# Nodes in 50 blocks of 125, with the block numbers rotated and the edge lists reloaded from doubled copies

## What was changed

The block size becomes the largest divisor of 6250 up to 128, that is 125, and there are 50 blocks, all full. The items are 831 + 49 = 880, so there are as many units and chunks as before. Each of the three edge lists is copied twice, one copy behind the other, into memory. A new part, `turn_lists`, counts the tiles before each block, takes as first block the one with the largest surplus of tiles before it over its share, counts the edges before it, and loads the lists again from that edge on. The graph is then built with node numbers counted from that block, modulo 6250; the attention pass, which gathers from the original features, keeps the original source numbers, and the softmax pass renumbers `src_tile` for the passes behind it. Node rows are read in and written out at the row where each block begins. Node tables have 6250 rows, and transfers of a block have 125 rows. The item passes are not edited otherwise.

```diff
-        self.blocks = -(-nodes // P)
-        self.tail = nodes - (self.blocks - 1) * P
+        self.size = max(n for n in range(1, P + 1) if nodes % n == 0)
+        self.blocks = nodes // self.size
...
+def edge_pieces(g):
+    G, whole = g.groups, (g.groups - 1) * P * P
+    full, rest = (g.edges // P) % P, g.edges % P
+    return [(lambda t: t[:, 0:G - 1, :], 0, whole, lambda f: f.rearrange("(g r c) -> r g c", r=P, c=P)),
+            (lambda t: t[0:full, G - 1, :], whole, full * P, lambda f: f.rearrange("(r c) -> r c", c=P)),
+            (lambda t: t[full:full + 1, G - 1, 0:rest], whole + full * P, rest, lambda f: f.rearrange("(r c) -> r c", r=1))]
...
+def turn_lists(nc, g, K):
+    G, NB, T = g.groups, g.blocks, g.whole_tiles
+    with ExitStack() as ctx:
+        M = Memory(nc, ctx, K, "turn")
+        rows = edge_rows(g, K)
+        dst_f, less = (M.within(K.acc, j * G * P, [P, G, P]) for j in range(2))
+        number = M.sb("number", [P, NB, 1])
+        before = M.sb("before", [P, NB, G])
+        tiles_before = M.sb("tiles_before", [P, NB])
+        score, rows_f = M.sb("score", [P, NB]), M.sb("rows_f", [P, 2, NB])
+        best, less_sum = M.sb("best", [P, 1]), M.sb("less_sum", [P, 1])
+        first_edge = M.sb("first_edge", [1, 1], I32)
+        chain, numbered, tiles_counted, totals = (M.sem(n) for n in ("chain", "numbered", "tiles_counted", "totals"))
+        less_counted, edges_before, edge_known, reloaded = (M.sem(n) for n in ("less", "edges_before", "edge_known", "reloaded"))
+        block = ctx.enter_context(nc.Block())
+        @block.gpsimd
+        def _(pool):
+            nc.gpsimd.iota(number[:, :, :], [[1, NB]], base=0, channel_multiplier=0,
+                           allow_small_or_imprecise_dtypes=True).then_inc(numbered, 1)
+        @block.tensor
+        def _(pe):
+            pe.wait_ge(tiles_counted, 1)
+            nc.tensor.matmul(K.bank[0][:, 0:NB], K.ones[:, :], tiles_before[:, :], start=True, stop=True).then_inc(totals, 1)
+            pe.wait_ge(less_counted, 1)
+            nc.tensor.matmul(K.bank[1][:, 0:1], K.ones[:, :], less_sum[:, :], start=True, stop=True).then_inc(edges_before, 1)
+        @block.vector
+        def _(dve):
+            link = [0]
+            def chained(ins):
+                link[0] += 1
+                ins.then_inc(chain, 1)
+                dve.wait_ge(chain, link[0])
+            chained(nc.vector.tensor_copy(dst_f[:, :, :], rows[0][:, :, :]))
+            dve.wait_ge(numbered, 1)
+            nc.vector.tensor_scalar(score[:, :], number[:, :, 0], float(-T), None, ALU.mult)
+            chained(nc.vector.tensor_scalar(rows_f[:, 0, :], number[:, :, 0], float(g.size), None, ALU.mult))
+            chained(nc.vector.tensor_tensor(before[:, :, :], bcast(dst_f[:, :, P - 1], 1, NB),
+                                            rows_f[:, 0, :].unsqueeze(2).broadcast_to([P, NB, G]), ALU.is_lt))
+            nc.vector.tensor_reduce(tiles_before[:, :], before[:, :, :], AX.X, ALU.add).then_inc(tiles_counted, 1)
+            dve.wait_ge(totals, 1)
+            chained(nc.vector.scalar_tensor_tensor(score[:, :], K.bank[0][:, 0:NB], float(NB), score[:, :], ALU.mult, ALU.add))
+            chained(nc.vector.tensor_reduce(best[:, :], score[:, :], AX.X, ALU.max))
+            chained(nc.vector.tensor_scalar(score[:, :], score[:, :], best[:, :], None, ALU.is_ge))
+            chained(nc.vector.tensor_tensor(score[:, :], score[:, :], rows_f[:, 0, :], ALU.mult))
+            chained(nc.vector.tensor_reduce(K.base[:, :], score[:, :], AX.X, ALU.max))
+            chained(nc.vector.tensor_scalar(less[:, :, :], dst_f[:, :, :], K.base[:, :], None, ALU.is_lt))
+            nc.vector.tensor_reduce(less_sum[:, :], less.rearrange("p g c -> p (g c)"), AX.X, ALU.add).then_inc(less_counted, 1)
+            chained(nc.vector.tensor_scalar(rows_f[:, 0, :], rows_f[:, 0, :], K.base[:, :], None, ALU.add))
+            chained(nc.vector.tensor_scalar(rows_f[:, 1, :], rows_f[:, 0, :], float(g.nodes), float(g.nodes), ALU.is_ge, ALU.mult))
+            chained(nc.vector.tensor_tensor(K.first_row[:, :], rows_f[0:1, 0, :], rows_f[0:1, 1, :], ALU.subtract))
+            dve.wait_ge(edges_before, 1)
+            nc.vector.tensor_copy(first_edge[:, :], K.bank[1][0:1, 0:1]).then_inc(edge_known, 1)
+        def reload(eng, engine, lists):
+            eng.wait_ge(edge_known, 1)
+            eng.wait_ge(K.twice_filled, 6 * 16)
+            first = nc.values_load_multi_w_load_instructions(
+                first_edge[0:1, 0:1], engines=(engine,), min_val=0, max_val=g.edges,
+                skip_runtime_bounds_check_because="it counts edges")[1][0]
+            for a in lists:
+                for part, start, count, shaped in edge_pieces(g):
+                    eng.dma_start(part(rows[a]), shaped(K.twice[a][bass.ds(first + start, count)])).then_inc(reloaded, 16)
+        @block.sync
+        def _(sp):
+            reload(sp, mybir.EngineType.SP, (0, 2))
+            sp.wait_ge(reloaded, 9 * 16)
+        @block.scalar
+        def _(act):
+            reload(act, mybir.EngineType.Activation, (1,))
...
-        arrays = [dst_f, src_f, end_f, start_f, src_f, rel_f]
+        arrays = [dst_f, src_f, end_f, start_f, own_f, rel_f]
         by_item = 4
-        def load_nodes(eng, first, last):
-            with eng.Fori(first, last) as b:
-                eng.dma_start(K.x[:, bass.ds(b, 1), :].rearrange("p a d -> p (a d)"),
-                              x[bass.ds(b * P, P), :]).then_inc(K.x_loaded, 16)
+        def load_nodes(eng, engine, first, last):
+            for b in range(first, last):
+                if (b - first) % 5 == 0:
+                    row = nc.values_load_multi_w_load_instructions(
+                        K.first_row[0:1, b:b + 5], engines=(engine,), min_val=0, max_val=g.nodes - g.size,
+                        skip_runtime_bounds_check_because="blocks begin within the nodes")[1]
+                eng.dma_start(K.x[0:g.size, b, :], x[bass.ds(row[(b - first) % 5], g.size), :]).then_inc(K.x_loaded, 16)
...
+            nc.vector.tensor_scalar(wraps[:, 0, :], flat(dst_f), K.base[:, :], float(g.nodes), ALU.is_lt, ALU.mult)
+            chained(nc.vector.tensor_scalar(wraps[:, 1, :], own_f.rearrange("p g c -> p (g c)"), K.base[:, :], float(g.nodes),
+                                            ALU.is_lt, ALU.mult))
+            nc.vector.scalar_tensor_tensor(flat(dst_f), flat(dst_f), K.base[:, :], wraps[:, 0, :], ALU.subtract, ALU.add)
+            chained(nc.vector.scalar_tensor_tensor(flat(src_f), own_f.rearrange("p g c -> p (g c)"), K.base[:, :],
+                                                   wraps[:, 1, :], ALU.subtract, ALU.add))
...
-            for into, rows in zip(row_bytes, (src_f, rel_f)):
+            for into, rows in zip(row_bytes, (src_f, rel_f, own_f)):
...
+            for twice, n in zip(K.twice, ("dst", "src", "edge_type_8")):
+                for start in (0, g.edges):
+                    act.dma_start(twice[start:start + g.edges].rearrange("(a b) -> a b", a=g.size),
+                                  W[n].rearrange("(a b) -> a b", a=g.size)).then_inc(K.twice_filled, 16)
...
+            nc.vector.memset(K.x[:, :, :], 0.0)
...
-        node_u = M.sb("node_u", [P, 2, CHUNK, TOPMOST + 3, HEADS])
+        node_u = M.within(K.ring, TILE_RING * ROW1, [P, 2 * CHUNK * (TOPMOST + 3) * HEADS]).rearrange(
+            "p (a k j h) -> p a k j h", a=2, k=CHUNK, h=HEADS)
...
+            tiles = g.tile_units * UNIT
+            wraps = K.member[:, 0:2, :, :].rearrange("p a k d -> p (a k d)")[:, 0:tiles]
+            nc.vector.tensor_scalar(wraps, K.src_tile[:, :], K.base[:, :], float(g.nodes), ALU.is_lt, ALU.mult).then_inc(relabel, 1)
+            dve.wait_ge(relabel, 1)
+            nc.vector.scalar_tensor_tensor(K.src_tile[:, :], K.src_tile[:, :], K.base[:, :], wraps, ALU.subtract, ALU.add)
...
-                    sp.dma_start(table[bass.ds(u.at(P), P), :], rows[:, u.s % 2, :]).then_inc(stored[u.s % 2], 16)
+                    sp.dma_start(table[bass.ds(u.at(g.size), g.size), :], rows[0:g.size, u.s % 2, :]).then_inc(stored[u.s % 2], 16)
...
-                    n = g.tail if isinstance(u.i, int) and u.at() == N - 1 else P
-                    sp.dma_start(table[bass.ds(u.at(P), n), :], fresh[0:n, u.s, :]).then_inc(row_stored[u.s], 16)
+                    row = nc.values_load_multi_w_load_instructions(
+                        K.first_row[0:1, bass.ds(u.at(), 1)], engines=(mybir.EngineType.SP,), min_val=0, max_val=g.nodes - g.size,
+                        skip_runtime_bounds_check_because="blocks begin within the nodes")[1][0]
+                    sp.dma_start(table[bass.ds(row, g.size), :], fresh[0:g.size, u.s, :]).then_inc(row_stored[u.s], 16)
...
+            lambda: turn_lists(nc, g, K),
...
-            lambda: attention_items(nc, g, K, W["x"], row_lists[0]),
+            lambda: attention_items(nc, g, K, W["x"], row_lists[2]),
```

(71 more changed lines are left out.)

## The computation

```python
x = ln(x + ln0(x + segment_sum(sigmoid(q[dst]*k[src]/sqrt(128)) * v[src], dst) @ Wo.T))    # attention
x = ln(x + ln1(segment_sum(softmax_by_dst(leaky(a_s[src] + a_d[dst])) * h[src], dst) + x @ skip_W))  # 4 heads
x = ln(x + ln2(relu(relu(((1+eta)*x + segment_sum(x[src], dst)) @ W1.T) @ W2.T)) + x)      # GIN
h = relu(x @ SW1 + segment_sum((x @ W1[r])[edge_type, src], dst) + x)                      # 8 relations
x = ln(x + h @ SW2 + segment_sum((h @ W2[r])[edge_type, src], dst))
```

## Baseline

| | us |
|---|---|
| Median of 3 runs | 6193.31 (6189.03 to 6194.15) |
| Profiled execution, its own time | 6185.05 |
| Its span | 6183.2 |
| GpSimd busy | 4174.2 (68%) |
| VectorE busy | 3280.4 (53%) |
| TensorE busy | 3168.1 (51%) |
| ScalarE busy | 1261.4 (20%) |

### Profiler output for the unedited kernel

How to read it: one execution, slowest core, us unless ns; L and a number is a source line. 1 busy time by engine, 2 the same in 40 slices (tenths; PEclk the granted TensorE clock), 3 DMA queues, 4 the chain that set the end, 5 groups by cost and what they waited for, 6 DMA issues and landing times. The chain is left out here.

```text
span 6183.2 us, 115373 instructions
## 1 busy us (share of the span) xinstructions
PE 3168.1 (51%) x16357; PEld 2621.3 (42%) x16358; DVE 3280.4 (53%) x10402; ACT 1261.4 (20%) x4830; POOL 4174.2 (68%) x4611
## 2 busy tenths in 40 slices
PE   4666666774555555124444449544444484444441
PEld 3665656534544544113333335333333343333331
DVE  5666666646777777753333337433333343333335
ACT  1444444434545545200000005100000020000000
POOL 3777777547777777257777773677777617777772
PEclk8778788656555655555555558655555585555555
DMA  2222222112222222112222223222222242222221
GB/s 65 53 54 53 54 54 54 34 28 56 56 56 56 56 56 56 29 47 54 55 55 54 54 53 126 87 54 54 54 54 55 58 167 55 54 54 54 54 53 41
DMA packets 233567, 358.50 MB, mean 58 GB/s; under 512 B 109905, under 2 KB 153956, under 8 KB 233060
## 3 DMA queue, kind: packets, MB, share of 16 engines
q0 software_dynamic: 131584, 273.35, 17.6%
q1 hardware_dynamic: 85484, 75.38, 3.6%
q10 hardware_dynamic: 15992, 4.80, 0.4%
HBM read 291.07 MB, written 62.12 MB: 57 GB/s over the span
## 5 line engine op out<-in xcount | busy, mean ns | idle before, releaser
L1082 PE MATMUL bank<-ring,member 128*128 x5280 | 1350.7, 436 | 1921.6 <-SPq L805 1310.7
L1082 PEld LDWEIGHTS bank<-ring,member 128*128 128x128 f32 x5280 | 1162.3, 324 | 2109.6 <-issue 2109.6
L825 POOL DMA_INDIRECT ring<-rel_table,rel_tile x1608 | 1546.9, 962 | 649.6 <-issue 453.4
L1027 DVE TENSOR_TENSOR acc<-acc,bank 128x128 f32 x2640 | 757.8, 287 | 1833.3 <-PE bank L1082 1523.0
L1172 POOL DMA_INDIRECT ring<-soft_table,src_row x880 | 854.9, 971 | 282.1 <-issue 264.5
L825 POOL DMA_INDIRECT ring<-in_x,src_tile x820 | 793.3, 967 | 254.2 <-issue 246.9
L825 POOL DMA_INDIRECT ring<-gin_table,src_tile x804 | 775.1, 964 | 250.3 <-issue 227.2
L1298 PE MATMUL bank<-ring,member 128*128 128x132 f32 x1760 | 422.9, 425 | 180.6 <-DVE ring L1401 139.5
L858 DVE TENSOR_TENSOR member<-col,node 128x512 f32<-128x512 f32 x660 | 456.5, 692 | 47.0 <-issue 46.3
L1298 PEld LDWEIGHTS bank<-ring,member 128*128 128x128 f32 x1760 | 387.2, 324 | 196.7 <-DVE ring L1401 164.0
L988 PE MATMUL bank<-own,attn_member_t 128*128 x1760 | 325.5, 342 | 261.7 <-SPq L805 231.4
(11 more groups left out here) (270 smaller groups left out, 4366.6 us busy)
## 6 DMA issues: line engine op xcount, KB each, us to landing
ring<-rel_table ACTq DMA_DIRECT2D x4096, 0.5 KB
ring<-rel_table SPq DMA_DIRECT2D x3072, 0.5 KB
ring<-gin_table ACTq DMA_DIRECT2D x2048, 0.5 KB
ring<-rel_table,rel_tile POOLq DMA_INDIRECT x1608
rel_table<-gin_nodes_rows SPq DMA_DIRECT2D x49, 512.0 KB, 2.6
rel_table<-rel_nodes_rows SPq DMA_DIRECT2D x49, 512.0 KB, 2.6
ring<-in_x SPq DMA_DIRECT2D x1536, 0.5 KB
ring<-gin_table SPq DMA_DIRECT2D x1536, 0.5 KB
```

Source lines behind the costliest of these rows:

```text
L825: pool.indirect_dma_start(out=K.ring[:, tile_slot(at), 0:D], out_offset=None, in_=table, in_offset=bass.IndirectOffsetOnAxis(ap=index[:, a ...
L1027: nc.vector.tensor_tensor(into, into, banks[u.s % 2][:, k * P:(k + 1) * P], ALU.add).then_inc(added, 1)
L1082: last = nc.tensor.matmul(banks[u.s % 2][:, k * P:(k + 1) * P], K.member[:, u.s, k, :], at_slot(K, slot[k], D), start=True, stop=True)
```

## A guess before measuring

GpSimd's nearly unbroken gathers were taken to set the item passes, untouched by the change. Added work of 14.6 + 16 + 5 + 8 + 1.4 = 45 us gave 6238 us, range 6215 to 6264 us.

## Timing with the edit

The edit cost 3.6% of the run time.

The kernel got slower: 6409.69 us (6408.17 to 6415.13, 4 runs) against 6191.17 us (6183.19 to 6194.15, 4 runs) of the kernel before on the same chip. The ratio is 1.0357, with a 95% interval of 1.034 to 1.0373. The profiled execution has a span of 6406.3 us, 223.1 us over that of before.

A forecast was written before the change was run, and what follows sets the result against it.

The forecast's parts named there:

- The step that failed: In the node passes, stores of 125 rows were expected to take as long as those of 128, adding no time.
- the chain of gathers: In the item passes, GpSimd's gathers, about 1.28 us each, set the length; the change removes nothing from them.
- The extra block: In the five node passes, a fiftieth block adds 14 us in sum, bounded at 16.4 us.
- the query rows: Work on these rows, counted beside the fiftieth block of the node passes, adds 0.6 us.
- The head: Before the first gather, where nothing overlaps, a new part adds 16 us and the graph's construction about 5 us.
- The building of the graph: Before the first gather, six more wide operations in the graph's construction add about 5 us.
- The tighter ring bound and the rotation: In the item passes, gathers wait for one item unit more: some 5 us in attention, 8 us in all.
- The relabelling in the softmax pass: Renumbering the source numbers in the softmax pass adds 1 or 2 us, counted as 1.4.
- The way to the other side: In the item passes, rotated order releases gathers earlier, reaching about 6190 us at best; faster by over 0.2%: chance 0.02.

## Looking back

### Why the prediction was wrong

**The main cause: the stores of a block of 125 rows run on 5 of the 16 DMA engines.** In the two node passes that write the relation tables a block stores 125 rows of 4 KB. In place of 8 rows on each of 16 engines, 25 rows go to each of 5. In the relation pass the DMA share of the stretch of stores was 31.1% (5/16 is 31.3%) in place of 48.7%, with 5 completion packets a store where there had been 16. Over the 219 us of that stretch the 6054 rows of 4 KB took 0.311 x 16 x 219/6054 = 0.18 us each, so a store takes an engine 25 x 0.18 = 4.5 us, and a block comes every 4.51 us in the relation pass where it came every 2.66 us. A row took longer too: before it was 0.487 x 16 x 126/6144 = 0.16 us, at which 25 rows would take 4.0 us. The median row is the same, 158 and 159 ns, but 10% of the rows took over 170 ns where 0.2% had. The new addresses are not the reason, since at the old ones, with the stores cut into 125 and 3 rows, a row also took 0.306 x 16 x 227/6060 = 0.18 us; what is stays open. The two passes, the GIN and the relation node pass, grew by 76.9 and 96.0 us of the 223.1 us in the span. With the same stores cut into 112 and 13 rows, nothing else altered, the changed kernel took 6243.7 us in place of 6409.7; cut into 124 and 1 it took 6486.2 us; and the kernel before the change, with nothing new but its stores cut into 125 and 3 rows, took 6376.8 us against 6189.7 us. The number of engines follows the row count at every cut that was run, in completion packets a store: 16 for 128 rows, 5 for 125, and for the stores in two pieces the sums 29 (16 + 13) for 112 and 13, 5 (4 + 1) for 124 and 1, and 8 (5 + 3) for 125 and 3. In each of these it divides the row count of its piece; what picks it, no run shows.

**The step that failed** is the one sentence that the stores of 125 rows would take as long as those of 128. It was put without a row behind it and so put at nothing a term that measured 166 us, what the changed kernel gets back when only these stores are cut into 112 and 13 rows. The direction, slower, was forecast, but from the other terms. With the number of engines known, the rows of before give a warning. In the relation pass the stretch of 145 us had a DMA share of 0.44, that is the work of 16 x 0.44 = 7.04 engines, and in the GIN pass 187 us at 0.34, 5.44 engines. On 5 engines, with rows as fast as before, the estimate is 145 x 7.04/5 = 204 us and 187 x 5.44/5 = 203 us at least, so both had to grow. The trace of before also had ScalarE waiting 24.6 us for its own stores in the relation pass: the store was at the edge of the critical path before.

**That the change takes nothing off the chain of gathers** was right. GpSimd's gathers set the item passes before and after; their number is the same and their pace nearly so. The attention gathers of after:

```profile
L939 POOL DMA_INDIRECT ring<-in_x,src_tile x820 | 794.8, 969 | 256.0 <-issue 248.1 <-PE bank L1113 7.8
```

They were 967 ns each with 254.2 us idle, and are 969 ns with 256.0 us.

**The extra block** was forecast at 14 us, and 0.6 for the query rows. With the relation stores cut into 112 and 13 rows the five node passes took 3.7, 4.5, 4.7, 4.2 and 2.4 us more than before the change, 19.5 us in all. That is the block and also what comes with it, so this term was too small by about 5 us, and even the 16.4 us, the length of the five stretches of before (804.2 us) divided by 49 and taken as a bound, was passed.

**The head** was forecast at 21 us and took 25.4 more. The new part, `turn_lists`, was well sized, 17.1 us from its first instruction to that of the next part, against 16:

```profile
43.16 0.65 DVE L427 CAST acc<-ring 128x896 f32<-128x896 int32 x1 [2.12 <-PEq L2074]
...
48.19 1.08 DVE L443 TENSOR_REDUCE turn_less_sum<-acc 128x1 f32<-128x896 f32 x1
...
50.02 0.15 DVE L449 CAST turn_first_edge<-bank 1x1 int32<-1x1 f32 x1
50.67 2.97 SPq L459 DMA_DIRECT2D ring<-twice  x6
...
60.22 0.18 POOL L526 IOTA prep_limit<- 128x49 f32 x1 [16.89 <-POOLq L2074]
```

The chain of VectorE takes 7 us of it and the reload of the lists some 9. The building of the graph and the query rows took 4.6 us more together, as forecast (5 and 0.6). What was left out are the 3.7 us by which the parts ahead of it took longer: SyncE issued the last load of the weights at 22.88 us in place of 18.76, and their first use moved from 25.4 to 29.6 us. ScalarE issues the copies to the doubled lists in the same time (from 0.73 to 6.06 us), which is the likely reason; it was not tried apart.

**The tighter ring bound and the rotation** were forecast at 8 us. The five item passes took 13.6 us more in the changed kernel, 7.6 of them in the first relation pass, and with the stores cut into 112 and 13 rows, the item passes untouched, 6.0 us more, 1.9 in that pass. So the size of the term holds roughly. The reason given for it, gathers that wait for sums, hardly shows: the idle time put down to TensorE before the attention gathers went from 7.3 to 7.8 us, where 5 us were forecast for that pass, which took 3.4 us more. Where the rest comes from is open, and the bound and the order of the blocks were not run apart.

**The relabelling in the softmax pass** was forecast at 1.4 us. The softmax gathers took 1.1 us less, and the gap ahead of them grew by 4.1 us, most of it the extra block. The two operations of the relabelling take 0.65 and 1.09 us on VectorE, and the first softmax gather starts 0.73 us after the first of them, beside the second, as it started 0.69 us after VectorE's first operation before the change:

```profile
1349.08 0.12 DVE L1435 MEMSET soft_crest<- 128x68 f32 x1 [9.82 <-PEq L1948]
1349.77 7.14 POOL L1172 DMA_INDIRECT ring<-soft_table,src_row  x1 [14.18 <-SPq L1092]
...
1382.01 0.65 DVE L1552 TENSOR_SCALAR member<-src_tile,base 128x832 f32<-128x832 int32 x1 [10.62 <-PEq L2074]
1382.70 1.09 DVE L1554 SCALAR_TENSOR_TENSOR src_tile<-src_tile,base,member 128x832 int32<-128x832 int32 x1
1382.74 0.98 POOL L1287 DMA_INDIRECT ring<-soft_table,src_row  x1 [15.01 <-SPq L1206]
```

So the relabelling did not show as a term of its own.

**The way to the other side**, a gain from the rotated order, was put at about 6190 us with all of the 7.3 us of waiting back in each of five passes and the head at next to nothing. That does not add up: 6238 - 36.5 - 21 = 6180.5 us. No gain of this kind showed, so it changes nothing in the outcome.

All other terms together were forecast at 45 us, and with the relation stores cut into 112 and 13 rows the kernel is 6243.7 - 6189.7 = 54 us slower than before. The predicted 6238 us is close to that kernel, not to the one that was measured, and part of the closeness is luck: the extra block and the head came out some 5 and 4 us above their terms, the item passes and the relabelling 2 and 1 us below.

### What to carry to other kernels

A block size is also the row count of every transfer of a block, and in these runs that count decided how many DMA engines moved it: 128 or 112 rows used 16, 125 used 5 and 124 used 4. Before such a change, multiply the DMA share of each stretch by 16 and compare with the engines that are left; where the product is larger, cut the transfer so that nearly all rows go in a count that was measured on 16 engines, here 112 or 128, and read the small packets a store of the new cut from its trace. A table written with small rows can hide the same fault: the attention node pass stores 125 rows of 544 bytes, also with 5 small packets a store in place of 16 (250 for 50 stores), and its copies still came every 3.27 us as before, since TensorE was busy for 171.39 of 184.00 us there.

### What was not expected of the hardware

- The number of engines could be read here without any per-engine view: small packets a store (16, 5, 29, 5, 8 for 128, 125, 112 + 13, 124 + 1 and 125 + 3 rows; a sum over both pieces), and the DMA share when the stores are the limit (31.1% for 125 rows, 24.9% and 25.4% for 124 and 1, where 5/16 is 31.3% and 4/16 is 25.0%).
- One row fewer was worse, not better: 124 rows in one piece with 1 behind took 76.5 us more than 125 in one.
- The average time of a row of 4 KB on an engine is not fixed, though the median is 158 to 159 ns in every stretch: 0.16 us with 128 rows in one store, 0.18 us with 125, and 0.617 x 16 x 130/6106 = 0.21 us with 112 and 13. The difference lies in the rows that take over 170 ns, 0.2%, 10% and 37% of them in the relation pass; no run here shows what makes them.
- The second issue on the queue cost little: the relation pass with 112 and 13 rows had its copies every 2.69 us, where one store of 128 rows had 2.66 us, though ScalarE waited 55.7 us for its stores in place of 24.6.
- TensorE's granted clock over the relation node pass fell from 0.95 to 0.86 when it waited for the stores, and its busy time there rose from 133.83 to 159.16 us for one more block. It is a result of the waits and not their cause: with the 112 and 13 rows the clock was 0.95 again, with TensorE busy for 135.30 us.
